# The state put back chunk by chunk behind the first FFN, and another TensorE order in the last attention

### What is the reference?

```python
def _L0_ffn_ref(x, up, down, perm):
    t = x.reshape(b * l, Dm)[:, perm]
    t = einsum('bhd,hdm->bhm', t.reshape(b * l, h, d), up)      # h 16, d 64, m 256
    t = einsum('bhm,hmd->bhd', gelu(t), down)
    return t.reshape(b * l, h * d)[:, argsort(perm)]

x = layernorm(x + _L0_ffn_ref(x, up, down, perm))

# second layer's attention: first a convolution over time, 3 taps, 1024 -> 768 features
x3 = conv_general_dilated(inputs, conv_w, (1,), 'SAME') + conv_b

# last attention, 2 sequences of 1024 tokens, one head of 256
attn = softmax(einsum('bqd,bkd->bqk', q, k) * scale)
out = einsum('bqk,bkd->bqd', attn, v)
```

### What does the change do?

GpSimd's part of a dense stage becomes a method, which the first FFN overrides: it scatters a chunk (8 indirect DMAs, 128 rows of 2 KB each) once that chunk is scaled, chunk `i - 1` behind the sums of chunk `i`. SyncE loads chunks 0 to 2 back within the FFN stage and chunk 3 in the convolution's stage, behind the weights of its first output tile. The convolution's VectorE waits for the chunks of a sequence at its first use. The rows in DRAM are now 512 tokens wide. The index tile and its semaphores live across both stages. In the last attention a turn on TensorE is next scores, transposes of this turn, values of the turn before; VectorE writes the outputs one turn later.

```diff
 class DenseLN:
+    def gpsimd_work(self, g):
+        for i in range(CHUNKS - 1):
+            self.ln.g_sums(g, i, self.g_ready())
+            self.ln.g_sqsums(g, i)
...
 class L0Ffn(DenseLN):
     def sync(self, e):
+        self.back.start(e)
         ...
         e.dma_start(self.down[:, :, :, :], self.w["down"]).then_inc(self.down_in, 16)
+        for i in range(CHUNKS - 1):
+            self.back.load(e, i)
+
+    def vector(self, v):
+        self.back.index(v)
+        super().vector(v)
+
+    def gpsimd_work(self, g):
+        for i in range(CHUNKS - 1):
+            self.ln.g_sums(g, i, self.acc_free)
+            self.ln.g_sqsums(g, i)
+            if i:
+                self.back.scatter(g, i - 1, self.ln.done)
+        for i in range(CHUNKS - 2, CHUNKS):
+            self.back.scatter(g, i, self.ln.done)
...
-def unpermute(nc, K, w, scratch):
...
+class Unpermute:
+    def start(self, e):
+        e.dma_start(self.idx[:, :], self.w["perm"]).then_inc(self.idx_in, 16)
+
+    def index(self, v):
+        v.wait_ge(self.idx_in, 16)
+        for i in range(CHUNKS):
+            v.tensor_scalar(self.rows[:, :, i], self.idx[:, :], float(CHUNKS), float(i), ALU.mult, ALU.add).then_inc(self.rows_ok, 1)
+
+    def scatter(self, g, i, done):
+        g.wait_ge(self.rows_ok, CHUNKS)
+        g.wait_ge(done, i + 1)
+        for k in range(KT):
+            g.indirect_dma_start(out=self.scratch, out_offset=bass.IndirectOffsetOnAxis(ap=self.rows[:, k, i:i + 1].bitcast(U32), axis=0),
+                                 in_=cols(self.K.X, i)[:, k, :], in_offset=None).then_inc(self.out[i], 16)
+
+    def load(self, e, i):
+        e.wait_ge(self.out[i], 16 * KT)
+        e.dma_start(cols(self.K.X, i), self.scratch.rearrange("(k p c) t -> c p k t", p=P, c=CHUNKS)[i]).then_inc(self.back[i], 16)
...
 def conv(...):
             def _(e):
                 e.dma_start(b[:, :], w["conv_b"]).then_inc(b_in, 16)
                 for m in range(M):
+                    if m == 1:
+                        back.load(e, CHUNKS - 1)
...
                 for u in range(UNITS):
                     m, bt = divmod(u, BATCH)
+                    if u < BATCH:
+                        for i in range(CHUNKS // BATCH):
+                            v.wait_ge(back.back[u * CHUNKS // BATCH + i], 16)
...
 def l3_attend(...):
             def _(t):
                 scores(0)
                 for n in range(N):
                     if n + 1 < N:
                         scores(n + 1)
-                    (transposes of n, then values of n)
+                    turn(n)
+                    if n:
+                        weigh(n - 1)
+                weigh(N - 1)
...
             def _(v):
                 for n in range(N):
                     ...
                     v.tensor_scalar(E[:, n % 2, :], E[:, n % 2, :], r[:, 3:4], None, ALU.mult).then_inc(e_ok, 1)
-                    (outputs of n - 1, where n > 0)
+                    if n >= 2:
+                        outputs(n - 2)
+                outputs(N - 2)
+                outputs(N - 1)
```

More of the change, by code:

```diff
@@ L340, in _ @@
                 self.gpsimd(g)
-                for i in range(CHUNKS - 1):
-                    self.ln.g_sums(g, i, self.g_ready())
-                    self.ln.g_sqsums(g, i)
+                self.gpsimd_work(g)
             @block.tensor
@@ L962, with __init__ @@
     MT = M // P
-    def __init__(self, s, K, w):
+    def __init__(self, s, K, w, back):
         super().__init__(s, K, acc=2)
-        self.w = w
+        self.w, self.back = w, back
         self.up = s.sb("up", [P, KT, self.M])
@@ L1061, in l0_ffn, with __init__ @@
-def l0_ffn(nc, K, w):
+class Unpermute:
+    def __init__(self, s, K, w, scratch):
+        self.K, self.w, self.scratch = K, w, scratch
+        self.idx = s.sb("idx", [P, KT], I32)
+        self.rows = s.sb("rows", [P, KT, CHUNKS], I32)
+        self.idx_in, self.rows_ok = s.sem("idx_in"), s.sem("rows_ok")
+        self.out = [s.sem(f"out{i}") for i in range(CHUNKS)]
+        self.back = [s.sem(f"back{i}") for i in range(CHUNKS)]
+    def start(self, e):
[13 more added lines that the diff above has]
+        e.dma_start(cols(self.K.X, i), self.scratch.rearrange("(k p c) t -> c p k t", p=P, c=CHUNKS)[i]).then_inc(self.back[i], 16)
@@ L1062, in l0_ffn @@
+def l0_ffn(nc, K, w, back):
     with Stage(nc, "l0ffn") as s:
-        L0Ffn(s, K, w).run(nc)
-    scratch = nc.dram_tensor("l0_state_rows", (D * BATCH, SEQ), F32, kind="Internal").ap()
-    unpermute(nc, K, w, scratch)
+        L0Ffn(s, K, w, back).run(nc)
 def host_l0ffn(i):
@@ L1080, with conv @@
 MASKED = -1.0e9
-def conv(nc, K, w, qkv):
+def conv(nc, K, w, qkv, back):
     M = 3 * W3 // P
@@ L1536, in v_tile, with l1_attn @@
         return v.scalar_tensor_tensor(z, acc, self.b[:, m:m + 1], x, ALU.add, ALU.add)
-def l1_attn(nc, K, w):
+def l1_attn(nc, K, w, back):
     with Stage(nc, "l1") as s:
         qkv = s.sb("qkv", [P, 3 * WK, T])
-        conv(nc, K, w, qkv)
+        conv(nc, K, w, qkv, back)
         block_attention(nc, K, w, qkv)
@@ L2963, in scores, with turn @@
                     last.then_inc(sc, 1)
[L2965 to L2969, removed]
+                def turn(n):
                     t.wait_ge(e_ok, n + 1)
@@ L2975, in _, with weigh @@
                     last.then_inc(turned, 1)
+                def weigh(n):
+                    b = n // QTS
                     t.wait_ge(pt_ok, n + 1)
@@ L2982, in _ @@
                     last.then_inc(op_ready, 1)
+                scores(0)
+                for n in range(N):
+                    if n + 1 < N:
+                        scores(n + 1)
+                    turn(n)
+                    if n:
+                        weigh(n - 1)
+                weigh(N - 1)
             @block.vector
@@ L2987, in _, with outputs @@
                 v.wait_ge(bv_in, 16)
+                def outputs(n):
+                    v.wait_ge(op_ready, n + 1)
+                    for m in range(DK):
+                        last = v.tensor_scalar(oT[:, m, n * P:(n + 1) * P], op[:, m, 0:P], bv[:, m:m + 1], None, ALU.add)
+                    last.then_inc(o_ok, 1)
                 for n in range(N):
@@ L3091, in build @@
         recycle(nc)
-        l0_ffn(nc, K, w["l0_ffn"])
-        recycle(nc)
-        l1_attn(nc, K, w["l1_attn"])
+        scratch = nc.dram_tensor("l0_state_rows", (D * CHUNKS, NT), F32, kind="Internal").ap()
+        with Stage(nc, "unperm") as s:
+            back = Unpermute(s, K, w["l0_ffn"], scratch)
+            l0_ffn(nc, K, w["l0_ffn"], back)
+            recycle(nc)
+            l1_attn(nc, K, w["l1_attn"], back)
         recycle(nc)
```

### What did one profiled run look like?

The page is one execution under the profiler, slowest core; times in us unless marked ns, Lnnn a source line. Parts: engine busy times, 40 slices in busy tenths (PEclk is TensorE's granted clock), DMA queues, the critical chain, the costliest instruction groups (busy, mean ns, idle before and its releaser), DMA issues. The chain is left out here.

```text
span 5663.9 us, 40653 instructions
## 1 busy us (share of the span) xinstructions
PE 5004.2 (88%) x14608; PEld 2394.5 (42%) x14608; DVE 3249.9 (57%) x3535; ACT 2119.2 (37%) x2860; POOL 2221.9 (39%) x1165
## 2 busy tenths in 40 slices
PE   8997859989868899958889999999999989977797
PEld 4443214457636444423334443443444434554343
DVE  1664238846457322249998998998999222023222
ACT  1563520035333111136666665665666111011111
POOL 1004210000022000039998998998999211001110
PEclk8898979999979999979999999999999999999899
DMA  2001030000010121141126446446443200000101
GB/s 71 1 1 37 15 141 23 23 30 1 8 32 1 38 71 67 48 116 36 40 66 171 133 132 174 133 131 152 147 132 110 91 30 0 23 1 8 38 0 59
DMA packets 170295, 358.22 MB, mean 63 GB/s; under 512 B 18222, under 2 KB 52142, under 8 KB 165998
## 3 DMA queue, kind: packets, MB, share of 16 engines
q1 hardware_dynamic: 162286, 327.82, 19.2%
q0 software_dynamic: 7808, 27.80, 1.4%
HBM read 299.98 MB, written 55.57 MB: 63 GB/s over the span
## 5 line engine op out<-in xcount | busy, mean ns | idle before, releaser
L2642 POOL TENSOR_TENSOR l2scan_h<-l2scan_dtx,l2scan_Bb 128x1024 f32<-128x1024 f32 x512 | 1199.4, 2361 | 72.1 <-DMA l2scan_Bb<-l_ssm 54.1
L2546 PE MATMUL l2scan_yp<-l2scan_h,ident 128*128 128x512 f32 x2048 | 986.9, 616 | 130.0 <-POOL l2scan_h L2667 118.0
L2611 ACT ACTIVATE l2scan_ring<-l2scan_dt,l2scan_A 128x512 f32<-128x512 f32 x1024 | 661.2, 681 | 502.0 <-DVE l2scan_h L2723 395.6
L2546 PEld LDWEIGHTS l2scan_yp<-l2scan_h,ident 128*128 128x128 f32 x2048 | 393.9, 195 | 658.4 <-issue 487.8
L2536 PE MATMUL l2scan_low_z<-state,l2scan_Wz 128*128 128x512 f32 x1024 | 486.4, 608 | 4.1 <-DMA l2scan_Wz<-l_attn_in_z 4.1
L2667 POOL TENSOR_TENSOR l2scan_h<-l2scan_h,l2scan_Cb 128x1024 f32<-128x1024 f32 x192 | 452.6, 2358 | 10.3 <-DVE l2scan_h L2712 2.6
L2207 PE MATMUL l2in_acc<-state,l2in_W 128*128 128x512 f32 x1024 | 444.3, 594 | 11.6 <-DMA l2in_W<-l_attn_in_x 11.6
L2723 DVE TENSOR_TENSOR l2scan_h<-l2scan_ring,l2scan_Cb 128x1024 f32<-128x1024 f32 (+1 forms) x384 | 394.5, 1041 | 42.7 <-DMA l2scan_Cb<-l_ssm 37.5
L2712 DVE TENSOR_TENSOR_SCAN l2scan_ring<-l2scan_ring,l2scan_carry,l2scan_h 128x512 f32<-128x512 f32 x320 | 392.8, 1273 | 0.0
L2712 DVE TENSOR_TENSOR_SCAN l2scan_ring<-l2scan_ring,l2scan_h 128x512 f32<-128x512 f32 x320 | 373.3, 1212 | 10.4 <-POOL l2scan_h L2642 10.4
L2333 PE MATMUL l2scan_oacc<-l2scan_oy,l2scan_oW 128*128 128x512 f32 x768 | 353.2, 592 | 0.3 <-DMA l2scan_oy<-l_y 0.3
(11 more groups left out here) (464 smaller groups left out, 7803.7 us busy)
## 6 DMA issues: line engine op xcount, KB each, us to landing
l2scan_oy<-l_y SPq DMA_DIRECT2D x192, 512.0 KB
l2scan_Wz<-l_attn_in_z SPq DMA_DIRECT2D x64, 512.0 KB, 3.6
l2scan_oW<-l_attn_out_w SPq DMA_DIRECT2D x192, 128.0 KB
l_xc<-l2in_xc SPq DMA_DIRECT2D x16, 1024.0 KB, 4.8
l2scan_xc<-l_xc SPq DMA_DIRECT2D x64, 256.0 KB, 5.4
l2scan_Bb<-l_ssm SPq DMA_DIRECT2D x32, 512.0 KB, 17.8
l2scan_Cb<-l_ssm SPq DMA_DIRECT2D x32, 512.0 KB, 24.5
l_y<-l2scan_zs SPq DMA_DIRECT2D x64, 256.0 KB, 5.0
```

Source lines behind the costliest of these rows:

```text
L2546: last = t.matmul(yp[:, :], K.ident[:, :], h[:, st % SLOTS, j, :], start=g == 0 and j == 0, stop=g == NSG - 1 and j == SGR - 1)
L2611: a.activation(bank(st, j), dt[:, q % 2, :], ACT.Exp, scale=A[:, ct, n:n + 1]).then_inc(dA_ok, 1)
L2642: g_.tensor_tensor(h[:, st % SLOTS], dtx[:, None, :].to_broadcast([P, SGR, NT]), Bb[:, g * SGR:(g + 1) * SGR, :], ALU.mult).then_inc(dBx_o ...
```

### How fast was the old version?

| What | Value |
|---|---|
| time, median of 3 (lowest, highest) | 5670.71 us (5668.78, 5671.64) |
| the profiled execution's own time | 5665.71 us |
| its span | 5663.9 us |
| TensorE busy (matmuls) | 5004.2 us, 88% of the span |
| VectorE, ScalarE, GpSimd busy | 57%, 37%, 39% |
| granted TensorE clock, mean of the span | 0.941 |
| stretch 762 to 833 us: TensorE busy, clock, DMA share | 11.88 us of 71, 0.53, 0.74 |
| stretch 4995 to 5179 us: TensorE busy, clock, DMA share | 138.66 us of 184, 0.94, 0.00 |

### What happened to the run time?

Change in run time: -1.5%.

| | before | after |
|---|---|---|
| median | 5669.74 us (4 runs) | 5580.85 us (4 runs, 5577.09 to 5583.94) |
| ratio | | 0.9848 (95%: 0.9835 to 0.9861) |
| the profiled execution's own time | 5665.71 us | 5583.94 us |
| its span | 5663.9 us | 5582.1 us |
| TensorE busy, share | 5004.2 us, 88% | 4992.1 us, 89% |

A forecast was written before the change was run, and what follows sets the result against it. Bounds: GpSimd's DMA issue behind the first FFN (51.2 us on the path) and TensorE's waits for ScalarE's copy in the last attention (42.9 us). 5670.7 - 38.5 - 41 = 5591 us, 8 times in 10 between 5580 and 5606 us.

The forecast's parts named there:

- State: Between first FFN and convolution: three of four chunks move under FFN work, convolution starts 40 us sooner, saving 38.5 us.
- GpSimd's extra issues: In the first FFN: GpSimd's added 10 us for a chunk should fit between its sums.
- 11.2 us were forecast: Behind the FFN's last scale: issue of one chunk, 10.2 us, and about 1 us for the stage's end stay.
- the term for the stage's end: Between the last scatter's issue and the convolution's stage: about 1 us.
- the 1.5 us put down for sharing the DMA engines: At the convolution's first matmul: its weights share DMA engines with the last scatter and reload, giving 1.5 us back.
- Attention: Last attention: TensorE's 42.9 us of waits for ScalarE's copy over 16 turns go, less 2 us, gaining near 41 us.
- The argument for the order: Last attention: the copy gets a whole score block; the exponential, 2.8 us behind scores, hides under transposes and values.
- the new wait in the turn without values: Last attention: the exponential is not hidden in the one turn without values, costing about 2 us.
- I count nothing for it: Last attention: with TensorE's gaps gone its clock may hold a little better, priced at nothing.
- The forecast's way to end slower: Last attention: TensorE gets half its clock, 260 us instead of 175 us, kernel about 5717 us; chance of slower 0.02.

### Why was the prediction right, and which of its terms missed?

The measured gain is 88.9 us, 5580.85 us where 5591 us was forecast. The main cause is that two pauses left the path: TensorE's 2.79 us wait in each turn of the last attention, with the clock that it cost (53.6 us), and three quarters of the state's way through DRAM between the first FFN and the convolution (37.0 us). With the attention's order alone the kernel gained 47.7 us and its stage fell from 188.0 to 134.4 us; with the state's part alone it gained 41.3 us and the stretch from the last scale to the convolution's first matmul fell from 61.3 to 24.5 us. That the time fell inside the stated range, 5580 to 5606 us, owes something to luck: it lies 0.85 us above the lower end, and two of the four executions (5577.1 and 5578.0 us) lie below it. The stages were foreseen, but one term of the attention's gain was put at nothing.

**State: 38.5 us forecast, 37.0 us in the trace.** The mechanism held. Three chunks went out and came back while the FFN worked, and the FFN's accumulating matmuls still span 145.3 us, so GpSimd's extra issues cost nothing that shows, as forecast. From the end of the scale to the next stage 11.2 us were forecast and 14.7 us measured, as the term for the stage's end was too small: 1 us was put down, and 3.98 us passed between the last scatter's issue and the next stage. With the last scatter left out the next stage followed the scale by 0.91 us, so the rest is a price of scattering just ahead of a stage's end. Another 0.76 us to the first scatter had no term in the sum. About half of this came back: the 1.5 us put down for sharing the DMA engines were not lost, since the first matmul followed the stage's start by 5.2 us, against 5.6 us before. What the sum did not have at all lies further on: between the convolution's first matmul and the last attention the four profiled kernels that put the state back in the new way took about 3 us more than the four that do it in the old (4172.8 to 4173.7 against 4170.2 to 4170.8 us), from a cause that stays open. The Trainium skill's page "Perfetto Trace Analysis", section "DMA Instruction — SWDGE (GPSIMD)", says that the profiled end of such an instruction is when the last descriptor has been generated, not when the data has moved. The trace agrees: the last issue ends at 777.1 us and DMA traffic stops near 778.5 us.

**Attention: 41 us forecast, 53.6 us in the trace. This is the step that missed.** The argument for the order held: exponential and copy are hidden behind scores, transposes and the values of the turn before, TensorE's waits inside the stage fell from 45.7 to 5.5 us, by 40.2 us; the new wait in the turn without values was 1.9 us, where 2 us were forecast, and one of 0.8 us for VectorE's output ahead of the last values had no term. What was given no price was the clock: "I count nothing for it". It was worth 9.8 us. It could be seen in the trace of before: the forecast took the stage as 16 turns of 10.93 us, 175 us, the length of an undisturbed turn, and so passed over the longer ones. Before, six of the 15 values blocks behind a 2.79 us wait took 5.47 us instead of 3.84, six times 1.63 us, at a granted clock of 0.94 over the stage and 0.68 in a slow block; after, none did and the clock was 1.00. Filling the wait with 2.6 us of unread matmuls, with the turn left at 10.93 us, brought the clock to 1.00, removed every slow block and shortened the stage to 179.3 us. Putting the wait back into the new order brought five slow values blocks and a slow scores block back and the stage to 189.1 us. So the pause costs the clock, the order as such does not matter. The page "TensorE: Matmul & The Clock Gate" of the Trainium skill, section "HAM oscillation — how this bites in real kernels", describes a kernel in which waits for DMA of about 3 to 5 us between short bursts send the array back to half rate again and again; the traces agree that recurring waits do so, with the differences that these were 2.79 us long and that nine of 15 passed without it.

The remaining 3.6 us are what a wait costs beside its idle time. A turn of before without slow blocks is 10.93 us, less its wait 8.14 us, and a turn of after is 7.88 us: 0.26 us a wait, times 14, as 16 waits went and two came. Of it 0.17 us is the end of the transposes, whose row is 1.04 us long but which the next block follows by 0.87 us where nothing waits, and 0.10 us the values block behind the wait, 3.84 us against 3.74. The sum 40.2 + 9.8 + 3.6 = 53.6 us closes.

**The forecast's way to end slower**, that TensorE without pauses would be granted half its clock and the kernel take about 5717 us, went the opposite way. TensorE was busy without a gap from 4979 to 5089 us at 1.00.

The two errors differ in sign: 1.5 us too much for the state, 12.6 us too little for the attention. The two stretches gained 90.5 us in the trace, where 79.5 us were forecast.

### What carries over to other kernels?

Where an engine that sets the pace pauses in every turn for a helper, take that pause as more than its idle row: compare the lengths of the same block from turn to turn, and count what the longer ones cost at the lower clock, and the 0.26 us that each pause cost here beside its idle time, as part of the gain. Where data must pass through DRAM between stages, send each piece when it is final; the piece that is left should not be scattered right at a stage's end, where it cost its issue and 3 us more. And read a gain of under 10 us in a 5.7 ms kernel from the stage in the trace, as executions of one kernel lie up to 22 us apart.

### What did the runs show of the hardware that was not expected?

- A wait of 2.79 us in a turn of 10.93 us was enough for TensorE's granted clock to fall behind five or six of the 15 such waits (values blocks of 5.47 us against 3.84, at 0.68 of full clock), in all three profiled kernels that had it; with 0.21 us left of the wait it never fell in the 15 turns.
- A wait cost TensorE 0.26 us beyond the idle time shown: about 0.17 us of overlap lost ahead of it and 0.10 us in the block behind it.
- Eight scatters ahead of a stage's end delayed the next stage by 13.75 us: 0.76 us to the first, 9.9 us of issue and 3.1 us behind the last.
- Scattering and reloading 6 MB beside the FFN changed the span of its accumulating matmuls by nothing that the traces show: 145.2 to 148.5 us with it, 145.3 to 148.5 us without.
